# Block gathers for tile copies, and edge loops written out, in a four-layer graph network on one core

## The diff under test

Tile copies. The table of tile starts is written to DRAM and read back as 112 rows of 8. Sixteen steps replace the 896 copies: GpSimd gathers, for tile t of all 112 groups and for half of its lanes, 64 edges of 128 bytes (8 KB in one row) into the buffer of the gathers, and SyncE stores that block to its places. Step i waits for the store of step i-1, and one step follows each of the scatter chunks 10 to 25.

Loops. The edge loops of all engines, GpSimd's gathers and SyncE's loads are written out, so that their waits and most addresses are constants. Increments that only stood between two waits are gone, and so is GpSimd's copy of 16 indices per turn of the ring. Arrivals of columns are reported by fours, not one by one. VectorE and GpSimd still read the records and release counts from tables.

```diff
+def written_out(n, extra, body):
+    for s in range(n + extra):
+        body(s, s // 2, s % 2)
...
-        def copy_tiles(eng, kind, part, c):
...
-                for w in range(GT):
-                    eng.dma_start(tiles_b[:, bass.ds((c - COPY_FROM) * (SPREAD // GT) + u // GT, 1), w, :],
-                                  given_dram[bass.ds(start[w], P), :].unsqueeze(1)).then_inc(s_copy[part], 16)
...
+            def store_block(i):
+                t, lane = i // 2, BLOCK_LANES * (i % 2)
+                sp.wait_ge(s_block, 16 * (i + 1))
+                sp.dma_start(tiles_b[lane:lane + BLOCK_LANES, :, t, :].rearrange("l g c -> g l c"),
+                             block_buffer().rearrange("g (l c) -> g l c", c=B_W)).then_inc(s_copy, 16)
+            for c in range(SEGMENTS[1], CHUNKS):
+                stage_rows(c, c // 2, c % 2)
+                if 0 <= c - 2 - BLOCKS_FROM < BLOCK_STEPS:
+                    store_block(c - 2 - BLOCKS_FROM)
...
+            def gather_block(i):
+                t, lane = i // 2, BLOCK_LANES * (i % 2)
...
+                wait(pool, s_copy, 16 * i)
+                pool.indirect_dma_start(block_buffer(), None, given_dram[:, :],
+                                        bass.IndirectOffsetOnAxis(ap=block_at[0:ROW_GROUPS, t:t + 1], axis=0),
+                                        element_offset=lane * B_W).then_inc(s_block, 16)
...
+            for c in range(BLOCKS_FROM, CHUNKS):
+                scatter(c, c // 2, c % 2)
+                if c - BLOCKS_FROM < BLOCK_STEPS:
+                    gather_block(c - BLOCKS_FROM)
...
-                    wait(pool, S[f"gc{u % LANES}"], r * (16 * RING_COLS // LANES) + 16 * (u // LANES + 1))
-                    pool.sem_inc(S["arrived"].sem, 1)
...
+                def landed_column(k, S=S):
+
+                    if k >= 0:
+                        wait(pool, S[f"gc{k % LANES}"], 16 * (k // LANES + 1))
+                        if k % HALF == HALF - 1 or k == COLS - 1:
+                            pool.sem_inc(S["arrived"].sem, k % HALF + 1)
+
+                def gather_columns(r, n=n, S=S):
...
+                    for u in range(min(RING_COLS, COLS - RING_COLS * r)):
+                        k = RING_COLS * r + u
+                        if u % HALF == 0 and r:
+                            wait(pool, S["sc"] if n == 2 else S["prod"], free[u // HALF] & TILE_MASK)
                             pool.sem_inc(s_apart["pool"], 1)
...
+                        landed_column(k - IN_FLIGHT)
+                        pool.indirect_dma_start(gath_all[:, u, :], None, table_dram[n][:, :],
+                                                bass.IndirectOffsetOnAxis(ap=index[:, k:k + 1], axis=0)).then_inc(S[f"gc{k % LANES}"].sem, 16)
...
                     if L.compact:
+                        wait(dve, S["w"], i + 1)
                         wait(dve, S["arrived"], (record[3] & COLUMN_MASK) + 1)
-                        dve.sem_inc(s_apart["dve"], 1)
-                        wait(dve, S["w"], i + 1)
...
-                pipeline(dve, GROUPS, 2, 2, 1, edges)
+                written_out(GROUPS, 1, edges)
...
-                pipeline(pe, GROUPS, 2, 2, 1 if L.mlp else 0, edges)
+                written_out(GROUPS, 1 if L.mlp else 0, edges)
```

More of the change, by code:

```diff
@@ L36 @@
 TCOLS = -(-TILES // P)
+B_WIDTH = 32
 PAIRS = GT // 2
@@ L54 @@
 SEGMENTS = (0, 8, 18, CHUNKS)
-COPY_FROM = 6
-BEHIND = 2
+BLOCKS_FROM = 10
+BLOCK_LANES = 64
+BLOCK_STEPS = GT * (P // BLOCK_LANES)
 GIVEN_FIRST, GIVEN_EACH = 10, 4
-assert COPY_FROM + BEHIND == SEGMENTS[1] and GIVEN_FIRST + GIVEN_EACH * (SEGMENTS[1] - 2) == CHUNKS
-SPREAD = TCOLS * P // (CHUNKS - COPY_FROM)
-assert SPREAD * (CHUNKS - COPY_FROM) == TCOLS * P and SPREAD % (2 * GT) == 0
+assert BLOCKS_FROM >= SEGMENTS[1] + 2 and BLOCKS_FROM % 2 == 0 and BLOCKS_FROM + BLOCK_STEPS + 2 <= CHUNKS
+assert GIVEN_FIRST + GIVEN_EACH * (SEGMENTS[1] - 2) == CHUNKS
+ROW_GROUPS = TCOLS * P // GT
+assert BLOCK_LANES * B_WIDTH <= 2 * GT * NF
 MARKS, PREFIXES, AHEAD = 8, 4, 4
@@ L243, in gnn_program @@
         release_dram = nc.dram_tensor("release", (1, 2 * HALVES), I32).ap()
+        starts_dram = nc.dram_tensor("tile_starts", (1, TCOLS * P), I32).ap()
         index_dram = nc.dram_tensor("columns", (P, COLS), I32).ap()
@@ L306, in gnn_program @@
         moments = sb("moments", [P, BLOCKS, 2])
-        index_r = [small[:, 10 + q, 0:RING_COLS].bitcast(I32) for q in range(2)]
         flat_keys, flat_index, turned_index = (side[:, TCOLS * P * i:TCOLS * P * (i + 1)] for i in range(3))
@@ L341, in gnn_program @@
         starts_row = carve(TCOLS * P).bitcast(I32)
+        block_at = carve(GT).bitcast(I32)
         placing = used[0]
@@ L425, in gnn_program @@
         s_scat = [sem(f"s_scat{q}") for q in range(2)]
-        s_copy = [sem("s_copy_sp"), sem("s_copy_act")]
+        s_blocks = sem("s_blocks")
+        s_block = sem("s_block")
+        s_copy = sem("s_copy")
         s_placed = sem("s_placed")
@@ L444, in gnn_program @@
                                    ("gc0", by_column, in_lane[0]), ("gc1", by_column, in_lane[1]), ("gc2", by_column, in_lane[2]),
-                                   ("gc3", by_column, in_lane[3]), ("arrived", by_column, COLS), ("copied", by_column, -(-COLS // RING_COLS)),
+                                   ("gc3", by_column, in_lane[3]), ("arrived", by_column, COLS),
                                    ("sc fl", s_e, TILES), ("trn ca cd big ev", s_c, BLOCKS)):
@@ L528, in gnn_program, with block_buffer @@
         tiles_b = rows_dram[1].rearrange("(g p t) c -> p g t c", p=P, t=GT)
-        def copy_tiles(eng, kind, part, c):
[L532 to L536, removed]
-                for w in range(GT):
-                    eng.dma_start(tiles_b[:, bass.ds((c - COPY_FROM) * (SPREAD // GT) + u // GT, 1), w, :],
-                                  given_dram[bass.ds(start[w], P), :].unsqueeze(1)).then_inc(s_copy[part], 16)
+        def block_buffer():
+            return gath_flat[0:ROW_GROUPS, 0:BLOCK_LANES * B_W]
         def pair_record(kind, i):
@@ L620, in body @@
                         wait(sp, S["arrived_tiles"], g * 2 - 2)
-                        sp.sem_inc(s_apart["sp"], 1)
                     wait(sp, S["sel"], g * 2 - 2)
-                    sp.sem_inc(s_apart["sp"], 1)
                     if L.mlp:
                         wait(sp, S["tr"], g - 1)
-                    sp.sem_inc(s_apart["sp"], 1)
                     if L.rowsA:
@@ L646, in edge_rows @@
                     tables(n, range(STORES - 1, STORES))
-                pairs(sp, 2, GROUPS, body)
+                for g in range(2, GROUPS):
+                    body(g, g // 2, g % 2)
             sp.wait_ge(s_out_rows, 2)
@@ L661, in _ @@
             sp.wait_ge(s_empty, 16)
[L663 to L668, removed]
+            sp.dma_start(starts_dram[:, :], starts_row[0:1, :]).then_inc(s_blocks, 16)
+            sp.wait_ge(s_blocks, 16)
+            sp.dma_start(block_at[0:ROW_GROUPS, :], starts_dram.rearrange("a (g t) -> (a g) t", t=GT)).then_inc(s_blocks, 16)
+            def store_block(i):
[7 more added lines that the diff above has]
+                    store_block(c - 2 - BLOCKS_FROM)
             edge_rows(0)
@@ L773, in scatter @@
                         stage[0][q][:, u * A_W:(u + 1) * A_W], None).then_inc(s_scat[q], 16)
-            pipeline(pool, CHUNKS, 2, 0, 0, scatter)
+            def gather_block(i):
+                t, lane = i // 2, BLOCK_LANES * (i % 2)
+                if i == 0:
+                    pool.wait_ge(s_blocks, 32)
+                    pool.wait_ge(s_empty, 16)
+                    for q in range(2):
+                        pool.wait_ge(s_given[q], 16 * (CHUNKS // 2))
+                wait(pool, s_copy, 16 * i)
+                pool.indirect_dma_start(block_buffer(), None, given_dram[:, :],
+                                        bass.IndirectOffsetOnAxis(ap=block_at[0:ROW_GROUPS, t:t + 1], axis=0),
+                                        element_offset=lane * B_W).then_inc(s_block, 16)
+            for c in range(2):
+                scatter(c, 0, c)
+            pairs(pool, 2, BLOCKS_FROM, scatter)
+            for c in range(BLOCKS_FROM, CHUNKS):
+                scatter(c, c // 2, c % 2)
+                if c - BLOCKS_FROM < BLOCK_STEPS:
+                    gather_block(c - BLOCKS_FROM)
             for q in range(2):
                 pool.wait_ge(s_scat[q], 16 * CHUNK * (CHUNKS // 2))
-                pool.wait_ge(s_copy[q], 16 * TCOLS * P // 2)
+            pool.wait_ge(s_copy, 16 * BLOCK_STEPS)
             pool.wait_ge(s_flag, 1)
@@ L879, in _ @@
                     wait(pool, s_e[n - 1]["sc"], TILES)
[L881 to L898, removed]
-                            pool.sem_inc(s_apart["pool"], 1)
[L900 to L912, removed]
-                    wait(pool, S[f"gc{u % LANES}"], r * (16 * RING_COLS // LANES) + 16 * (u // LANES + 1))
-                    pool.sem_inc(S["arrived"].sem, 1)
```

(56 more changed lines are left out.)

## The computation

```python
s, v = s @ W_nl0, einsum('nmi,mk->nki', v, W_nl1)            # node features
w = relu(edge_feature @ W_fc1) @ W_fc2                       # weights of each edge; none in layer 2
xs, xv = s[dst], v[dst]                                      # gather of node rows by edge
tp = concat(w0 * xs, w3 * dot(xv, sh1), (w1 * xs) x sh1, w2 * xv, w4 * cross(xv, sh1))
agg = segment_sum(tp, src, num_segments=N) / DENOM           # sum of edges by node
out = agg @ W_out + skip                                     # then a gate; a norm stands ahead of each layer
```

## Where the time went without the edit

| | us |
|---|---|
| median of 3 runs | 5928.08 (5924.93 to 5928.27) |
| profiled execution | 5932.17, span 5930.6 |
| busy: TensorE / VectorE / ScalarE / GpSimd | 4445.0 / 3536.2 / 3435.8 / 4029.7 |
| mean granted clock of TensorE | 0.849 |

### Profiler output for the unedited kernel

How to read it: one execution, slowest core, us unless ns; L and a number is a source line. 1 busy time by engine, 2 the same in 40 slices (tenths; PEclk the granted TensorE clock), 3 DMA queues, 4 the chain that set the end, 5 groups by cost and what they waited for, 6 DMA issues and landing times.

```text
span 5930.6 us, 130589 instructions
## 1 busy us (share of the span) xinstructions
PE 4445.0 (75%) x24426; PEld 3348.4 (56%) x24427; DVE 3536.2 (60%) x11476; ACT 3435.8 (58%) x14607; POOL 4029.7 (68%) x4467
## 2 busy tenths in 40 slices
PE   7894121499999999788888886556666877777777
PEld 5552111366666668577777775444444766666666
DVE  8894000477777777566666675333333666666667
ACT  0000000366655654677777776677778677777775
POOL 6777777777777775577666656777777377666664
PEclk8897555799999999899999997555555799999999
DMA  8533333344444441232222222333333133222221
GB/s 309 178 84 74 80 79 79 76 88 88 88 88 88 88 87 43 66 77 73 70 68 66 66 58 59 77 77 78 78 78 79 44 77 76 70 69 68 65 65 45
DMA packets 644389, 484.26 MB, mean 82 GB/s; under 512 B 437925, under 2 KB 552036, under 8 KB 644148
## 3 DMA queue, kind: packets, MB, share of 16 engines
q0 software_dynamic: 181776, 292.84, 19.9%
q1 hardware_dynamic: 380004, 149.20, 10.4%
q10 hardware_dynamic: 82496, 40.92, 2.4%
HBM read 400.40 MB, written 96.88 MB: 84 GB/s over the span
## 4 chain that ended last, share of the span: by engine, by line
issue 28%; PE 15%; DVE 14%; DVEq 10%; DMA 10%; POOL 4%; POOLq 1%; SPq 0%; ACT 0%; ACTq 0%
DMA gath<-table,rows 7%; DVE acc L1512 7%; PE bank L1929 6%; DVEq L543 3%; DMA gath<-table,small 3%; POOL gath L938 2%; PE bank L1983 2%; PE bank L1933 2%; DVEq L102 2%; DVE work L1529 2%; DVEq L1512 2%; POOL gath L900 2%; DVE work L1526 2%; PE bank L1935 1%; PE bank L1975 1%
## 5 line engine op out<-in xcount | busy, mean ns | idle before, releaser
L938 POOL DMA_INDIRECT gath<-table,small x2346 | 2233.4, 952 | 999.4 <-issue 610.2
L1106 ACT ACTIVATE sel<-acc,rows 128x32 f32<-128x32 f32 x10560 | 2302.1, 314 | 579.5 <-DVE acc L1503 480.8
L1512 DVE TENSOR_TENSOR acc<-acc,bank 128x160 f32 (+1 forms) x3520 | 1214.6, 345 | 1145.4 <-PE bank L1929 565.7
L1933 PE MATMUL bank<-work,sel 128*128 128x160 f32 (+1 forms) x5280 | 1419.2, 350 | 397.1 <-DVE acc L1512 379.3
L1933 PEld LDWEIGHTS bank<-work,sel 128*128 128x128 f32 x5280 | 831.4, 189 | 745.2 <-DVE acc L1512 614.6
L1935 PE MATMUL bank<-work,sel 128*128 128x160 f32 x5280 | 1151.3, 300 | 0.0
L900 POOL DMA_INDIRECT gath<-table,rows x880 | 835.0, 949 | 345.5 <-issue 194.1
L771 POOL DMA_INDIRECT rows_a<-acc x782 | 757.0, 968 | 277.9 <-issue 237.3
L1935 PEld LDWEIGHTS bank<-work,sel 128*128 128x128 f32 x5280 | 911.0, 191 | 46.6
L1907 PE MATMUL bank<-w,work 64*128 64x224 f32 (+2 forms) x5280 | 922.6, 369 | 18.1 <-DVE work L1547 10.0
L1929 PE MATMUL bank<-gath,sel 128*128 x1760 | 627.2, 513 | 381.1 <-DVE acc L1512 318.8
(11 more groups left out here) (291 smaller groups left out, 3659.3 us busy)
## 6 DMA issues: line engine op xcount, KB each, us to landing
rows<-rows_b SPq DMA_DIRECT2D x330, 128.0 KB
gath<-table,small POOLq DMA_INDIRECT x2346
rows_a<-acc ACTq DMA_DIRECT2D x1, 30360.0 KB, 103.1
rows<-rows_a SPq DMA_DIRECT2D x110, 256.0 KB
acc<-in_rows_a SPq DMA_DIRECT2D x34, 793.5 KB, 4.8
gath<-table,rows POOLq DMA_INDIRECT x880, 2.6
acc<-in_rows_b SPq DMA_DIRECT2D x34, 368.0 KB, 3.9
rows_a<-acc POOLq DMA_INDIRECT x782
```

The source lines that it names most:

```text
L938: pool.indirect_dma_start(gath_all[:, u, :], None, table_dram[n][:, :], bass.IndirectOffsetOnAxis(ap=index_r[q][:, u:u + 1], axis=0)).then ...
L1106: i = act.activation(sel[q][:, t, at:at + BIN], hot, ACT.Copy, scale=e[:, k:k + 1])
L1512: dve.tensor_tensor(sums, sums, bank(6 + b, P, 256 * h, 256 * h + L.width), ALU.add).then_inc(S["fl"].sem, 1)
L1933: pe.matmul(out, sel[qv][:, t, 96:224], work[:, a + NF:a + NF + L.width], start=True, stop=False, skip_group_check=True)
```

## Measured

New time over old: 0.9572, so faster.

The kernel after takes 5673.42 us, the median of 8 runs (5667.96 to 5682.65), against 5928.38 us before (8 runs); the ratio is 0.9572 (95% interval 0.9561 to 0.9582), so 255 us less.

What follows compares the result with a forecast made beforehand. GpSimd's issue was taken to bound the scatters and layers 0 and 2, waits with VectorE layers 1 and 3. 5928 + 20 - 35 - 10 - 160 = 5743, with some 20 allowed: 5765 us, 8 in 10 between 5620 and 5890.

Steps and rivals of the forecast that it cites:

- the main term: Layers 1 and 3: addresses, register waits and extra increments go, 0.09 us a tile, 80 us a layer, 160 for both.
- Layer 0: GpSimd issues at 1.33 us a gather against 1.25; constant waits could give back 70 us, 35 taken.
- a loop of waits with TensorE: Layers 1 and 3: VectorE's idle of 137.9 and 64.1 us, half of it issue, queue and this loop.
- the next limit, GpSimd: Layers 1 and 3: after the saving, GpSimd's 782 x 1.25 = 980 us and TensorE leave little more.
- The scatter stage: GpSimd's issue sets the end; removing 896 copies frees nothing, 16 block gathers of about 1.3 us add 20 us.
- The feared case: Scatter stage: block gathers wait for the previous store, 10 us in each of 16 steps; 6050 us; slower by over 0.2%: 0.10.
- Layer 2: GpSimd is at its issue floor; the index copies (49 of 208 ns) go, -10 us.
- code fetch and coarser arrivals: Whole kernel: some 20 us allowed for fetching longer code and for arrivals by fours, which cost latency, not pace.
- GpSimd's own writing out: GpSimd's gathers: constant waits save 35 us in layer 0, dropped index copies 10 us in layer 2.

## Afterwards

### Why the prediction was right, and where its sizes were off

The forecast was 5765 us in a range of 5620 to 5890; measured were 5673. The direction and the place were right, and the main term was too small. Layer 0 was put 37 us too fast, layers 1 and 3 together 76 us too slow, so the errors partly cancel in the sum.

- The main cause is VectorE's edge loop in layers 1 and 3. In the hardware loop VectorE left holes of about 0.25 us ahead of the additions and ahead of the products of each pair of tiles; written out, a pair can take 1.90 us where it took 2.29. Writing out that loop alone makes the kernel 5689.82 us (ratio 0.9612), and putting it alone back into the changed kernel makes it 5932.25 us (ratio 1.0024), slower than before. Both of these runs also change the order of VectorE's two waits and the increment between them, which by themselves are 27 us (5689.4 us, ratio 0.9618, with the old ones put back beside the written out loop). That the holes are its queue working out waits and addresses in registers, as the forecast had it, is a reading: the holes come and go with the loop, and the chain's share of VectorE's queue fell from 10% to 1%, but no run parts the registers from the rest of the loop. With VectorE's loop put back, writing out the other engines left layers 1 and 3 at 1122.4 and 1124.3 us, as before.
- The step that failed is the size of this term: the forecast took 0.09 us a tile, 80 us in each of layers 1 and 3. Measured are 119.5 and 116.8 us, 0.136 and 0.133 us a tile. The profile had the price: GpSimd waited 69.7 us in 700 us of layer 1 for VectorE's products, which is 69.7 / 700 x 1124 = 112 us a layer. The forecast shared out VectorE's idle time by guess, some of it to a loop of waits with TensorE, and did not read what the next limit, GpSimd, was losing to it. The 68.7 us that the profile put down to TensorE ahead of the additions were VectorE's too: they fell to 8.4. The forecast did name that limit rightly: 782 gathers at 1.25 us.
- The scatter stage: the forecast had +20 us for 16 block gathers on GpSimd, and nothing for the 896 tile copies taken away. Measured +20.1: each block gather takes 0.94 to 0.95 us plus 0.30 of issue, and none waits for the store ahead of it (10.5 us to landing, where the steps are 30.5 us apart). The feared case of 10 us a step did not come.
- Layer 0: 35 us forecast, +1.9 measured. The step that failed is that GpSimd's constant waits shorten it. GpSimd does the same 451 gathers in 600 us. What the loops gave there TensorE's written out loop took back: with TensorE's loop alone put back the gathers of layer 0 take 1155.1 us instead of 1175.2. The gather instructions of layer 0 also became longer, 960 ns for 949 in the mean, 10 us in all; with VectorE's loop alone put back they are at 948. Why is open.
- Layer 2: the forecast had 10 us for the index copies; 17.6 were measured. The 48 copies in the trace are 10.3 of them. The gather instructions give 5.0 more (745.8 us in all, then 740.8), and GpSimd's idle time is all but the same (252.4 us, then 250.6).
- For code fetch and coarser arrivals together 20 us were allowed. TensorE's written out loop alone costs 31 us in the changed kernel: with its loop put back the kernel takes 5633.88 us (ratio 0.9519). Coarser arrivals were not tried by themselves. On code fetch, the Trainium skill (Runtime: NRT & Kernel Launch, section "Instruction fetch mechanics") says that code comes in blocks of 16 KiB over a DMA queue and that crossing a block is "mostly hidden". The 16 KB packets on TensorE's queue agree; those on the other queue are of 8.2 KB (3.19 MB / 389). By "mostly hidden" the longer code should cost next to nothing; 31 us were measured, though no run shows that they come from the packets themselves.
- GpSimd's own writing out was taken as small: the 35 us in layer 0 and the index copies. With VectorE's loop gone it is worth 136 us: GpSimd's loop alone put back makes the kernel 5803.62 us (ratio 0.9802). With both GpSimd's and TensorE's loops put back it is 5716.4 (0.9662), and TensorE's alone put back 5633.88 (0.9519), so beside TensorE's loop GpSimd's costs 85 us: part of the 136 us comes only with the two together.

In terms of 5928 us: VectorE's loop with its waits -230, block gathers +20 (from the trace; no run has them alone), GpSimd's gathers and TensorE's loop together -53 (0.9662 to 0.9572). That makes -263 where the change measured -254; the 9 or 10 us left are ScalarE's and SyncE's loops, which no run had by themselves, and noise.

What stays open is how GpSimd's loop costs what it does: the copies are some 10 us in each of layers 1 to 3, and layer 0, which has none and whose reports go by fours either way, loses 35.8 us too. And it is open whether a landing is late because of the 16 KB packet itself. The packets are ahead of late gathers far more often than of others (32 of 52 against 64 of 400), and 52 late gathers become 16 when TensorE's loop is put back, but no run changed the packets alone.

### What to carry to other kernels

Look for holes of the same length that stand at the same place in every turn of a loop, whatever the profile names as their releaser. Busy time hides them, and they count only on the engine that holds the pace. Price them by what the next engine in line loses to that one (here 112 us a layer, 119.5 and 116.8 measured). Write out the loop of the engine that holds the pace, then look which one holds it now. Here that was GpSimd, whose loop was worth another 136 us, while TensorE's written out loop lost 31. So try each engine's loop by itself.

### What the runs showed that was not expected

- Written out code can be slower: TensorE's, which brings 167 more packets of 16 KB (212 against 45), costs 31 us, or 83 us beside GpSimd's loop.
- An indirect gather of 112 rows of 8 KB takes GpSimd 0.95 us, the same as 128 rows of 640 bytes:

```profile
433.00 0.95 POOL L793 DMA_INDIRECT gath<-rows_given,acc  x1 [0.30 <-issue]
```

- On VectorE, one increment of a semaphore between two waits, together with their old order, was seen as 0.16 us ahead of the products of most pairs, and as 27 us in the whole kernel.
